# An attention and feed-forward layer on eight cores: row maxima spread evenly over a stage, subtractions between ring transfers, values of chunks 2 and 3 moved into the projections

## What was changed

It has three parts.

**Values.** `V_FIRST` now has all eight value units of chunk 2 and the first four of chunk 3. Each step j of chunk 2 has four value matmuls instead of two, each step of chunk 3 two instead of none. `V_LATER` has four units left, which stand in the last 16 slots of stage 0, two matmuls per slot. The first 16 slots of stage 0 have no value matmuls; the "rb" units stand at slots 8, 12, ... 28.

**Rounds.** `slot_rounds` puts a stage's rounds in a row and spreads them over all of its slots (in stage 3 over the first six groups, which is the order of before). Stage 0 has 40 rounds in 32 slots, stage 1 has 72 in 64 and stage 2 has 104 in 96. A slot with two rounds is now the last slot of every group.

**Subtractions.** `centre2(c, m)` now stands alone in GpSimd's queue. For c >= 1, subtraction m follows the transfer of the tile 10 + m places behind "wo" 7. For c = 0 nothing changes.

```diff
-V_FIRST = {0: range(8), 1: range(8), 2: range(4), 3: range(0)}
-V_LATER = [(2, u) for u in range(4, 8)] + [(3, u) for u in range(8)]
-N_VFIRST = 20
+V_FIRST = {0: range(8), 1: range(8), 2: range(8), 3: range(4)}
+V_LATER = [(3, u) for u in range(4, 8)]
+N_VFIRST = 28
...
+STAGE_ROUNDS = [[(G, k) for G in range(8 * c + 2, min(8 * c + 10, 8 * NCH)) for k in range(len(a_rounds(G)))]
+                for c in range(NCH)]
...
 def slot_rounds(c, p, i):
 
-    G = 8 * c + p + 2
-    if G >= 8 * NCH:
-        return []
-    r = a_rounds(G)
-    lo, hi = i * len(r) // NK[c], (i + 1) * len(r) // NK[c]
-    return [(G, k) for k in range(lo, hi)]
+    r, s = STAGE_ROUNDS[c], p * NK[c] + i
+    if c == NCH - 1:
+
+        return r[s * len(r) // (6 * NK[c]):(s + 1) * len(r) // (6 * NK[c])]
+    return r[s * len(r) // NS[c]:(s + 1) * len(r) // NS[c]]
...
-    if n == 0:
-        return [("val", c, u, 8, 8) for (c, u) in V_LATER]
...
+SHARE0 = [0]
+for _n in range(NS[0]):
+    SHARE0.append(SHARE0[-1] + (1 if _n >= 8 and _n % 4 == 0 else 0) + (2 if _n >= NS[0] - 4 * len(V_LATER) else 0))
...
+def section0():
+    s = [("rb", 0, m, 4, 1) for m in range(6)]
+    for k, (c, u) in enumerate(reversed(V_LATER)):
+        s.insert(6 - k, ("val", c, u, 8, 8))
+    return s
...
-            def centre2(c):
-
-                e.wait_ge(ln2_mean, c + 1)
-                for m in range(8):
-                    if m >= 2:
-                        e.wait_ge(ln2_app, 8 * c + m - 1)
-                    e.tensor_sub(cen[m % 2], resid[c % 2][m], mean2).then_inc(ln2_cen, 1)
+            def centre2(c, m):
+
+                if m == 0:
+                    e.wait_ge(ln2_mean, c + 1)
+                if m >= 2:
+                    e.wait_ge(ln2_app, 8 * c + m - 1)
+                e.tensor_sub(cen[m % 2], resid[c % 2][m], mean2).then_inc(ln2_cen, 1)
...
-                    if t == TILE_NO["wo", c, 7, 0] + RING:
-                        centre2(c)
+                    for m in range(8):
+                        if t == TILE_NO["wo", c, 7, 0] + RING + (m if c > 0 else 0):
+                            centre2(c, m)
```

More of the change, by code:

```diff
@@ L162, in base_section @@
     return s
+SHARE0 = [0]
[6 more added lines that the diff above has]
+    return s
 def section(n):
+    if n == 0:
+        return section0()
     base = base_section(n)
@@ L214, in share @@
 def share(c, n):
+    if c == 0:
+        return SHARE0[n]
     total = sum(u for (_, _, _, _, u) in SECTIONS[c])
```

## The program it belongs to

```python
def attn(x, Wq1, Wk1, Wq2, Wk2, Wv, Wo, bo):       # x: layernorm of the input
    q1, k1 = heads(x @ Wq1.T, 4), heads(x @ Wk1.T, 4)
    q2, k2 = heads(x @ Wq2.T, 8), heads(x @ Wk2.T, 8)
    v = heads(x @ Wv.T, 64)
    logits = (q1 @ k1.T) * (q2 @ k2.T) * 32 ** -0.5
    out = softmax(causal(logits)) @ v
    return out @ Wo.T + bo

x = x + attn(layernorm(x), ...)
y = layernorm(x)
x = x + (silu(y @ wg.T / 127) * (y @ wu.T / 127)) @ wd.T / 127      # 3072 hidden
```

## The kernel as it stood

| | us |
|---|---|
| median of three timed runs | 1218.78 (1217.73 to 1221.46) |
| profiled execution, its own time | 1226.38 |
| its span on the slowest core, core 7 | 1224.8 |
| spans of cores 0 to 3 | 1207.4 to 1211.7 |
| spans of cores 4 to 7 | 1216.4 to 1224.8 |

### One profiled run, no edit

How to read it: one execution, slowest core, us unless ns; L and a number is a source line. 1 busy time by engine, 2 the same in 40 slices (tenths; PEclk the granted TensorE clock), 3 DMA queues, 4 the chain that set the end, 5 groups by cost and what they waited for, 6 DMA issues and landing times.

```text
span 1224.8 us, 20236 instructions; the slowest of 8 cores (1207.4 to 1224.8 us)
## 1 busy us (share of the span) xinstructions
PE 1100.1 (90%) x6240; PEld 439.5 (36%) x6240; DVE 637.2 (52%) x821; ACT 549.1 (45%) x732; POOL 432.2 (35%) x567
## 2 busy tenths in 40 slices
PE   2888789798999889999999888999999999989998
PEld 0333224333344333433333333333333333434443
DVE  2555656677444555765555656766666401521111
ACT  3465445354444422645555434645555552223200
POOL 1434400014455432245554421242333331465630
PEclk9899869887999998999999999999999999999888
DMA  8420421142888686759777753432222434254442
GB/s 215 118 69 1 70 47 43 27 69 41 138 133 133 118 134 158 135 114 183 140 152 144 188 149 87 89 107 77 71 79 78 148 100 125 86 183 135 138 146 87
DMA packets 70918, 136.51 MB, mean 111 GB/s; under 512 B 23264, under 2 KB 23392, under 8 KB 70560
## 3 DMA queue, kind: packets, MB, share of 16 engines
q0 software_dynamic: 41232, 107.77, 41.1%
q1 hardware_dynamic: 29584, 27.45, 7.8%
HBM read 142.32 MB, written 29.36 MB: 140 GB/s over the span
## 4 chain that ended last, share of the span: by engine, by line
PE 75%; DVE 10%; issue 6%; ACT 4%; DMA 4%; SPq 0%; DVEq 0%; POOL 0%; ACTq 0%; POOLq 0%
PE ps L790 27%; PE ps L802 12%; PE ps L727 11%; PE ps L708 6%; PE ps L660 5%; DVE mpart L983 4%; PE ps L768 4%; PE ps L611 2%; PE ps L744 1%; PE ps L644 1%; DMA xf<-xT 1%; DVE xn L974 1%; ACT Pt L902 1%; PE ps L674 1%; PE ps L779 1%
## 5 line engine op out<-in xcount | busy, mean ns | idle before, releaser
L983 DVE TENSOR_REDUCE mpart<-ps 128x2 f32<-128x1024 f32 (+2 forms) x320 | 340.7, 1065 | 233.7 <-PE ps L660 151.5
L902 ACT ACTIVATE Pt<-ps 128x1024 bf16<-128x1024 f32 (+1 forms) x320 | 286.2, 894 | 293.8 <-PE ps L708 174.6
L790 PE MATMUL ps<-xn,ring 128*128 128x512 bf16 x1536 | 376.5, 388 | 24.9 <-DVE actg L1072 15.4
L790 PEld LDWEIGHTS ps<-xn,ring 128*128 128x128 bf16 x1536 | 148.7, 99 | 216.3 <-issue 71.0
L573 POOL DMA_DIRECT2D ring<-wscr x187 | 102.8, 550 | 278.4 <-PE ps L790 138.4
L802 PE MATMUL ps<-h,ring 128*128 128x512 bf16 x768 | 191.4, 398 | 1.7 <-DVE resid L1076 1.6
L727 PE MATMUL ps<-Pt,VO 128*128 128x512 bf16 (+3 forms) x640 | 178.4, 362 | 0.0
L660 PE MATMUL ps<-K,Q 33*128 33x512 bf16 (+3 forms) x640 | 117.0, 359 | 34.3 <-DVE mpart L983 33.5
L1072 DVE SCALAR_TENSOR_TENSOR actg<-th,ps 128x512 f32<-128x512 f32 x96 | 65.8, 686 | 133.9 <-ACT th L940 133.2
L708 PE MATMUL ps<-Q,K 33*128 33x512 bf16 (+3 forms) x640 | 117.6, 363 | 9.1 <-ACT Pt L902 6.8
L542 POOL TENSOR_TENSOR h<-actg,cen 128x512 bf16<-128x512 f32 x96 | 122.7, 1278 | 3.7 <-ACT cen L937 2.2
(11 more groups left out here) (77 smaller groups left out, 892.2 us busy)
## 6 DMA issues: line engine op xcount, KB each, us to landing
ring<-wscr POOLq DMA_DIRECT2D x187, 256.0 KB, 3.1
wscr<-ring POOLq DMA_DIRECT2D x80, 256.0 KB, 5.4
ring<-wgT POOLq DMA_DIRECT2D x40, 256.0 KB, 5.3
ring<-wuT POOLq DMA_DIRECT2D x40, 256.0 KB, 5.4
ring<-wdT POOLq DMA_DIRECT2D x40, 256.0 KB, 5.2
xf<-xT SPq DMA_DIRECT2D x8, 1024.0 KB, 11.2
resid<-xT SPq DMA_DIRECT2D x32, 256.0 KB, 7.2
out<-resid SPq DMA_DIRECT2D x32, 256.0 KB, 3.5
```

The source lines that it names most:

```text
L790: mm = e.matmul(fb, ring[t % RING][:, k * 128:(k + 1) * 128], xn2[k], start=(k == 0), stop=(k == 7))
L902: e.activation(Pt[n % 2].rearrange("p (a t) -> p a t", a=2)[:, :, off:512], S_PS.rearrange("p (a t) -> p a t", a=2)[:, :, off:512], AF.Exp ...
L983: e.reduce_max(mpart[G % 2].rearrange("p (a x) -> p a x", a=2)[:, :, qt * 4 + rd:qt * 4 + rd + 1], frm.rearrange("p (a t) -> p a t", a=2)[ ...
```

## Measured

About level: a run takes 0.28% less time than it did.

| | before | after |
|---|---|---|
| median of the comparison, us | 1219.4 | 1216.25 |
| ratio after / before, 95% interval | | 0.9972 (0.9959 to 0.9984) |
| own time of the profiled execution, us | 1226.38 | 1220.91 |
| its span on the slowest core, us | 1224.8 | 1219.3 |

The change makes the kernel 0.28% faster, which lies just inside the 0.3% that count as no change. The forecast was 1213 us and -0.5%, the range 1203 to 1224.

A forecast was written before the change was run, and what follows sets the result against it. TensorE, on the last-ending chain for three quarters of the span, gains only by waiting less or clocking higher. Terms +4.4 - 4.5 - 1 + 1 - 2.5 - 3.4 = -6.0 took the 1218.8 us median to 1213, range 1203 to 1224.

The forecast's parts named there:

- chunk 2 becomes what chunk 1 is: Projections: with eight value units at full clock, chunk 2 goes from 31.3 to 34.7 us, +3.4.
- Chunk 3, forecast +1 (-1 to +8): Projections: 32 more matmuls mostly fit into TensorE's waits, and denser work wins back some clock; +1 us.
- Stage 0, forecast -4.5: Stage 0: with double slots spread and most values gone, it goes from 75.5 to 71 us.
- I take 0.25: Stage 0: each of 40 rounds costs 0.25 us over the chain of rounds, between 0.19 and 0.48.
- the clock takes it back: Rival, chance 0.15: half clock in chunk 3 and stage 0's sparse slots makes the sum +9.5, 1228 us.
- Stage 2, forecast +1 (-1 to +4): Stage 2: no gain from spreading; second rounds become wider, +3 us if all is waited for, taken as +1.
- That neighbourhood is the same wherever the double slot stands: Stages 1 and 2: a moved double slot costs the same, 1.6 and 1.3 us each, so spreading gains nothing.
- nothing for stage 2: Stage 2: subtractions between ring transfers change nothing, as VectorE's new wait is nearly nothing in its longer slots.
- Stage 3, forecast -2.5: Stage 3: spread ring transfers give -3 us, VectorE's new wait for the last subtraction +0.5.
- Tail, forecast -3.4 (-5 to -1): Tail: no wait for the first "up" tile, second gate about 3 us earlier, about 1 more from clock.
- only moved about: Rival, chance 0.18: stage 0 gives 0, bound by exponentials and sums, the rest stands; -1.5, 1217 us.
- Hidden: Rival, chance 0.12: lone double slots in stages 1 and 2 cost only their matmuls, gaining 12 us; 1201 us.

The follow-up runs named there:

- e12: e5 with all eight value units of chunk 3 in the projections and none in stage 0; 1209.24 us, ratio 0.9926.
- e2: The kernel before with only the values moved, and the fill list of stage 0 that belongs to them; 1218.32 us, ratio 1.0006.
- e3: The kernel before with only the rounds of row maxima spread; 1221.18 us, ratio 1.0021.
- e4: The kernel before with only the subtractions put between ring transfers; 1212.31 us, ratio 0.9957.
- e1: The changed kernel with the eight subtractions of stage 2 in one block again; 1211.29 us, ratio 0.9945.
- e6: The changed kernel with VectorE's multiplications of stage 2 served 8 units of fill later; 1212.94 us, ratio 0.9938.
- e5: e1 with the rounds of before in stages 1 and 2, so spread in stage 0 only; 1209.79 us, ratio 0.9909.
- e11: e5 with the four value units of stage 0 in its first 16 slots instead of its last 16; 1204.84 us, ratio 0.9881.

## Looking back

### Why the prediction was right and wrong

The time, 1216.25, is in the range and in the forecast's own range (1206 to 1219), and the direction is right; the size is half of what was said, and terms missed in both directions. That the direction and the size came out so well is luck. The forecast added up the stages of one core to -6.0, and the same stages add up to +1.5 in the medians; the measured gain is that the slowest core moved 2 to 3 us closer to the others, of which the prediction says nothing. Also, two of the signs that it named for being wrong came: the first half of stage 0 stood close to half clock, 0.52 to 0.57 on every core, and stages 1 and 2 changed by 9.0 us, not by 4 at most.

- **Chunk 2, forecast +3.4: missed, +1.0.** The step "chunk 2 becomes what chunk 1 is" took the row with the same number of units for the price. Chunk 1 has something else in it: at the same 30.2 to 30.5 us of TensorE, its DMA share is 0.20 and GpSimd works 15.8 us instead of 12.6. In e12 chunk 3 had eight units as well and took 32.2. Which of chunk 1's other work costs the 2.4 us was not tried. With chunk 3 below, the projections give -0.6 where the forecast was +4.4; the +2.2 of the table is not the change's.
- **Chunk 3, forecast +1 (-1 to +8): missed below the low end, -1.6 in the median.** The mechanism (denser TensorE wins back clock) was right, and it went all the way to 1.00.
- **Stage 0, forecast -4.5: -2.6, mis-sized.** The step "I take 0.25" us per round over the chain assumed that the clock would come and go over the whole stage. In fact the first half stood at 0.53 to 0.54 and the second at 0.85 to 0.89. The slots are spread evenly, 2.0 to 2.6 us each, no longer 3.5 and 3.8 in the last two groups. The rival "the clock takes it back" described the first half rightly, and its price (77 us and more) was too high: with its halves at 0.55 and 0.50 (core 0), e12 took 74.8. The Trainium skill, TensorE: Matmul & The Clock Gate, Part 1 (the HAM clock gate), says that the array's clock is halved after little recent work and full while it is busy. The trace agrees in the direction: 0.85 and 0.95 in the halves with values, 0.50 to 0.56 in those without (core 0). But TensorE isn't at rest in these: in e12's second half, at 0.50 throughout, its longest pause is 1.1 us.
- **In e2 and e3 neither part alone gives what both give.** Values alone +2.3, spreading alone -1.3, together -2.6 in the medians; with 1.2 us between two kernels of one order, only the +2.3 against the -2.6 is beyond doubt.
- **Stage 1, forecast -1 (-4 to +3): +0.8, right within its bounds**, by a longer group 1 and shorter last groups.
- **Stage 2, forecast +1 (-1 to +4): missed, +8.2.** Two steps failed. "That neighbourhood is the same wherever the double slot stands" left out what a wait does to the clock: by the estimate above 1.2 to 1.6 us for the double slot, as forecast, and 1.6 to 3.4 us of half clock behind it in groups 1 and 2 (e3: +4.8 for the stage, which with e4's +3.5 makes up the 8.2). Why the clock drops there and stays up in groups 3 to 7, where the waits look the same, was not tried. And "nothing for stage 2" of the subtractions, because its slots are longer: I had the mechanism (a subtraction behind a transfer behind a tile of "down") and looked for it in stage 3 only. A longer slot helps VectorE, but the transfers wait for TensorE's tiles, which come by the same long slots: GpSimd idled 3.81 us at one of them, where I had reckoned with a transfer and a subtraction of 1.8 us together. It costs 3.5 us alone (e4) and 3.6 in the changed kernel (e1, e6).
- **Stage 3, forecast -2.5: -1.9.** The idle ahead of the reciprocal went; the new wait is 2.05 us instead of 0.9 at most, and how much of it reaches TensorE was not separated. With e5's order the stage gains 3.5. The rest, 1.6 us, is in its first group: core 0 of after takes 39.80 us there at a clock of 0.96, e11 38.20 at 1.00, with 2.5 and 2.7 us of waits for row maxima: one more drop of the clock, not a wait.
- **Tail, forecast -3.4 (-5 to -1): -5.2, just past the far end.** The wait was as in the prediction; the clock behind it gave 40 x 0.05 = 2 us on core 0, where I had put 1.

Of the rivals, "only moved about" gave 1217 us, close to the time, by another sum: it had stage 0 at nought. "Hidden" is excluded by stages 1 and 2.

### What to carry to other kernels

A double slot or a wait of 1 to 2 us cost 1 to 2 us where the clock stayed up, and 1.6 us more for each drop of the clock behind it: when waits are moved, look at the granted clock of the stretch that receives them, and put filler matmuls where the clock is low, since there they can cost less than nothing. An instruction that is put between transfers inherits what the transfers wait for; compare when it is due with when the transfer before it is released, in every stage apart. Try the parts stage by stage: here the spreading won in stage 0 and lost in stage 2, the subtractions won in stage 3 and the tail and lost in stage 2, and keeping only the winners, with the values early in stage 0, took the gain from 0.3% to 1.2%. And where the metric is the slowest of eight cores, look at their mean too: a sum of one core's stages says nothing of how far the slowest is from it.

### What the runs showed of the hardware

- VectorE's multiplication of two 128x512 tiles took 2.25 us at 526.77, with GpSimd's subtraction (1.28 us) starting 0.4 us after its recorded start; alone it takes 0.69. The same stands in the changed kernel's tail (2.27). In stage 2 of e1, with its block, the longest on core 0 is 0.90, and before it is 1.18 there and 1.67 in the tail. The Trainium skill, SBUF — State Buffer, section on the two separate sides, says that VectorE's instruction with two inputs in this memory and GpSimd's reads exclude each other for a whole instruction; the trace agrees in size, since 2.25 is 0.69 and the 1.28 of a subtraction and some more, though by the recorded starts it was the earlier of the two that was held up.
- 32 matmuls more made a stretch of TensorE shorter, twice: chunk 3 (31.4 to 29.8 us in the median, at 0.67 and 1.00) and the first half of stage 0 (34.2 to 31.8 on core 0, at 0.55 and 0.95).
- The same instructions in the same group took 33.0 us at a mean clock of 0.95 on one core and 31.4 at 1.00 on another (e1): one drop to half clock, 1.6 us.
- Two orders that are alike in a stretch, with the same waits, differed in its clock (0.96 and 1.00 in the first group of stage 3). The group takes 39.7 to 39.8 us on all eight cores of the changed kernel and 38.2 on six of e11's, but 39.7 and 39.8 on the other two. So what went before weighs, and chance too; which part of the order it is was not found.
